# A graph network's edge loop: cycles of eight gathered groups and one picked group instead of sixteen and one

## The edit

- A cycle has 8 gathered steps in place of 16, and still one picked group; there are 108 cycles in place of 58, and 12 extra steps at the end in place of 14. Gathered steps go from 4 + 58 x 16 + 14 = 946 to 4 + 108 x 8 + 12 = 880, gathers from 2838 to 2640, picked groups from 57 to 107. The early tails stay, one in each of the first 16 cycles after the first.
- Every step holds a whole picking run (9 matmuls) in place of half a one (5 or 4); a semaphore of its own says that a run is done.
- A picked group's tail is spread over the two cycles after it, the bias rows of early and picked tails have a buffer each, and the masks are made for two tiles at a time.

```diff
 WIN = 48
 EPS = 1e-5
 PAD_NODE = 64
-PERIOD = 16
+PERIOD = 8
 BLOCKS = 9
 RUN_PARTS = (6, 5)
-RUN_BLOCKS = (5, 4)
 PARTS = sum(RUN_PARTS)
 LOW_BITS = 12
 SPLIT_BITS = 6
@@ -43,11 +42,11 @@
 LEAD_TILES = LEAD // ROUND * ROUND_TILES
 GATHER_TILES = PERIOD // ROUND * ROUND_TILES
 CYCLE_TILES = GATHER_TILES + TILES
-CYCLES = 58
-EXTRA = 14
+CYCLES = 108
+EXTRA = 12
 EXTRA_TILES = EXTRA // ROUND * ROUND_TILES
-PAD_TILES = 5
-COUNT_PIECES = PERIOD
+PAD_TILES = 7
+COUNT_PIECES = 2 * PERIOD
 ALL_TILES = EARLY * TILES + LEAD_TILES + CYCLES * CYCLE_TILES - TILES + EXTRA_TILES
 
 
...
                     if j == 0 and 0 < c <= EARLY:
-                        load_tail(c - 1 + it, (c - 1 + it) * TILES, step_summed(c - 1, 7, it) if c > 1 else None)
-                    if j == (6 if c <= EARLY else 0) and not first:
-                        load_tail(p_group(c - 1, it), p_tile(c - 1, it), step_summed(c, 1, it) if c <= EARLY else step_summed(c - 1, 7, it))
+                        load_tail(c - 1 + it, (c - 1 + it) * TILES, step_summed(c - 1, 6, it) if c > 1 else None)
+                    if j == 4 and not first:
+                        load_tail(p_group(c - 1, it), p_tile(c - 1, it),
+                                  step_summed(c, 2, it) if c <= EARLY else step_summed(c - 1, 6, it))
...
@@ -688,8 +687,8 @@
 
             def pick(r, c, it):
                 n, t, q = c + it, r // 2, r % 2
-                act.wait_ge(summed, step_summed(c, 2 * r + 2, it))
-                act.wait_ge(p_mask_ready, n + 1)
+                act.wait_ge(p_run_done, n * runs + r + 1)
+                act.wait_ge(p_mask_ready, 2 * n + t // 2 + 1)
                 if q == 0 and (t >= 2 or c):
                     act.wait_ge(p_h_ready, n * TILES + t - 1)
                 act.sem_inc(waited)
...
-                    if j == 1 and not first:
+                    if j == 0 and not first:
                         pick(runs - 1, c - 1, it)
-                    if j % 2 and 1 < j < PERIOD and not final:
-                        pick((j - 3) // 2, c, it)
+                    if 0 < j < PERIOD and not final:
+                        pick(j - 1, c, it)
                     if (k - 3) % FOLD == FOLD - 1:
                         copy_sums(k - 3, it)
-                    if j == 10 and not first:
+                    if j == 2 and c >= 2 or j == 6 and 0 < c <= EARLY or j == PERIOD + 2:
                         copy_sums_tail(k - 3, it)
...
-                    if j == 0 and 0 < c <= EARLY:
-                        keep_tail_h(place_e(c - 1, it), step_summed(c - 1, PERIOD - 1, it))
-                    if j == 2 and 0 < c <= EARLY:
-                        rectify_tail(step_summed(c, 1, it))
-                    if j == 6 and not first:
-                        keep_tail_h(place_p(c - 1, it), step_summed(c, 5, it))
+                    if j == 1 and 0 < c <= EARLY:
+                        keep_tail_h(place_e(c - 1, it), step_summed(c, 0, it))
+                    if j == 3 and 0 < c <= EARLY:
+                        rectify_tail(step_summed(c, 2, it), 0)
+                    if j == 5 and not first:
+                        keep_tail_h(place_p(c - 1, it), step_summed(c, 4, it))
+                    if j == 7 and not first:
+                        rectify_tail(step_summed(c, 6, it), 1)
...
@@ -1041,25 +1038,25 @@
                 if t == 0:
                     dve.wait_ge(p_key_in, 16 * (n + 1))
                 if t >= 2 or c:
-                    dve.wait_ge(summed, step_summed(c, 4 * t - 4, it))
+                    dve.wait_ge(p_run_done, n * runs + 2 * (t - 1))
                 else:
                     dve.wait_ge(h_turned, chunks * units)
                 nc.vector.tensor_tensor(
                     p_hot[:, t % 2, :, :], p_key[:, t * P:(t + 1) * P].unsqueeze(1).to_broadcast([P, BLOCKS, P]),
                     key_iota_ps.unsqueeze(2).to_broadcast([P, BLOCKS, P]), ALU.is_equal).then_inc(p_hot_ready, 1)
...
-                    if j == 4 and not first:
+                    if j == 0 and not first:
+                        sum_picked(2, c - 1, it)
+                    if j == 2 and not first:
                         sum_picked(3, c - 1, it)
                         unpack_words(c - 1, it)
+                    if j in (4, 6) and not final:
+                        sum_picked((j - 4) // 2, c, it)
+                    make_hot(k, it)
+                    make_hot_t(k, it)
+                    if j == 1 and 0 < c <= EARLY:
+                        dst_hot_t_tail(c - 1 + it, place_e(c - 1, it), step_summed(c - 1, 6, it) if c > 1 else None)
+                    if j == 2 and 0 < c <= EARLY:
+                        dst_hot_tail((c - 1 + it) * TILES, step_summed(c, 0, it) if c > 1 else None)
                     if j == 5 and not first:
-                        dst_hot_t_tail(p_group(c - 1, it), place_p(c - 1, it), step_summed(c, 1, it) if c <= EARLY else step_summed(c - 1, 7, it))
-                    if j in (3, 7, 11) and not final:
-                        key_hot((j + 1) // 4, c, it)
-                    if j in (6, 10, 14) and not final:
-                        sum_picked((j - 6) // 4, c, it)
-                    if j == 0 and 0 < c <= EARLY:
-                        dst_hot_tail((c - 1 + it) * TILES, step_summed(c - 1, 9, it) if c > 1 else None)
+                        dst_hot_t_tail(p_group(c - 1, it), place_p(c - 1, it),
+                                       step_summed(c, 2, it) if c <= EARLY else step_summed(c - 1, 6, it))
                     if j == 6 and not first:
-                        dst_hot_tail(p_tile(c - 1, it), step_summed(c, 3, it) if c <= EARLY else step_summed(c - 1, 9, it))
+                        dst_hot_tail(p_tile(c - 1, it), step_summed(c, 4, it) if c <= EARLY else step_summed(c, 0, it))
+                    if j in (1, 3, 5) and not final:
+                        key_hot((j + 1) // 2, c, it)
                     if j == PERIOD - 1 and more:
                         key_hot(0, c + 1, it)
-                    make_hot(k, it)
-                    make_hot_t(k, it)
-                    ends_e = 0 < c <= EARLY
+                        part_masks(0, c + 1, it)
+                    if j == 2 and not final:
+                        part_masks(1, c, it)
+                    ends_e = 1 < c <= EARLY + 1
                     if k % FOLD == 0 and k >= 2 * FOLD:
                         if k == 2 * FOLD:
...
                             dve.wait_ge(xt_in, 64)
                         add_out(k - 7, it)
                     if k % FOLD == 1 and k >= 2 * FOLD:
                         after = None
-                        if not first and j == 13:
+                        if j == 1 and ends_e:
+                            after = place_e(c - 2, it)
+                        if j == 5 and c >= 2:
+                            after = place_p(c - 2, it)
+                        if j == PERIOD + 5:
                             after = place_p(c - 1, it)
-                        if ends_e and j == 9:
-                            after = place_e(c - 1, it)
                         add_out(k - 6, it, after)
-                    if j == 12 and not first:
+                    if j == 0 and ends_e:
+                        add_out_tail(c - 2 + it, step_summed(c - 1, 7, it), it, k - 7)
+                    if j == 4 and c >= 2:
+                        add_out_tail(p_group(c - 2, it), step_summed(c, 3, it), it, k - 7)
+                    if j == PERIOD + 4:
                         add_out_tail(p_group(c - 1, it), step_summed(c, 11, it), it, k - 7)
-                    if j == 8 and ends_e:
-                        add_out_tail(c - 1 + it, step_summed(c, 7, it), it, k - 7)
-                    if j == PERIOD - 1 and c < EARLY:
-                        dst_hot_t_tail(c + it, place_e(c, it), None if first else step_summed(c, 7, it))
...
@@ -1318,16 +1323,19 @@
                 if k == fetched - 1:
                     mm.then_inc(end_folded, 1)
 
-            def run_p(r, h, c, it):
+            def run_p(r, c, it):
                 n, t, q = c + it, r // 2, r % 2
-                if h == 0 and (r >= 2 or c):
+                if q == 0:
+                    pe.wait_ge(p_hot_ready, n * TILES + t + 1)
+                if r >= 2 or c:
                     pe.wait_ge(p_picked, n * runs + r - 1)
-                for i in range(RUN_BLOCKS[0] * h, RUN_BLOCKS[0] + RUN_BLOCKS[1] * h):
+                for i in range(BLOCKS):
                     first, m = i + RUN_PARTS[0] * BLOCKS * q, RUN_PARTS[q]
-                    nc.tensor.matmul(
+                    mm = nc.tensor.matmul(
                         ps_run[:, q, 0:m * words].rearrange("p (j w) -> p j w", j=m), p_hot[:, t % 2, i, :],
                         h_tab[:, first:first + BLOCKS * (m - 1) + 1:BLOCKS, :],
                         start=(i == 0), stop=(i == BLOCKS - 1))
+                mm.then_inc(p_run_done, 1)
 
...
@@ -1372,25 +1380,29 @@
                     make_z(k - 1, it)
```

(132 more changed lines are left out.)

## The program it belongs to

```python
h = jnp.maximum(_layernorm(x, axis=-1), 0.0)
x_i, x_j = h[dst], h[src]                      # 48 features each
tmp = jnp.concatenate([x_i, x_j, edge_attr], axis=1)   # 400000 x 128
hidden = jax.nn.relu(tmp @ W1 + b1)            # 128 wide
msg = hidden @ W2 + b2                         # 48 wide
out = x + jax.ops.segment_sum(msg, dst, num_segments=12500)
```

## Where the time went without the edit

| | before |
|---|---|
| median of 3 runs (lowest, highest) | 3659.81 us (3658.93, 3660.19) |
| the profiled execution's own time, its span | 3658.51 us, 3656.7 us |
| mean granted TensorE clock | 0.886 |
| PE busy | 3025.8 us (83%) |
| DVE busy | 2276.9 us (62%) |
| ACT busy | 1575.4 us (43%) |
| POOL busy | 2755.9 us (75%) |
| gathers (POOL, L558) | x2838, mean 944 ns, idle before them 866.7 us, of which 770.7 us "issue" |
| picking matmuls (PE, L1327) | x4104, mean 415 ns, busy 1165.5 us |
| `add_z` (DVE, L1020), `make_hot` (L995), `make_hot_t` (L1008) | x946 each; mean 554, 297, 610 ns |
| `key_hot` (DVE, L1047), `sum_picked` (L1069) | x228 each; mean 1344, 1056 ns |
| `pick` (ACT, L698) | x2508, busy 625.1 us |

### Profiler output for the unedited kernel

The page is one execution under the profiler, slowest core; times in us unless marked ns, Lnnn a source line. Parts: engine busy times, 40 slices in busy tenths (PEclk is TensorE's granted clock), DMA queues, the critical chain, the costliest instruction groups (busy, mean ns, idle before and its releaser), DMA issues.

```text
span 3656.7 us, 87220 instructions
## 1 busy us (share of the span) xinstructions
PE 3025.8 (83%) x18452; PEld 2737.9 (75%) x18452; DVE 2276.9 (62%) x6092; ACT 1575.4 (43%) x6025; POOL 2755.9 (75%) x2916
## 2 busy tenths in 40 slices
PE   6688889888888888888887788888788888888787
PEld 6687878787778877777877677777677877777677
DVE  8666666666666666666656566666666666656653
ACT  6344444444444444444444444444444444444432
POOL 7777777777777777777777777777777777777776
PEclk9988898888988799899889998989998889898975
DMA  9533343443333333333333333333333333333334
GB/s 278 113 102 104 101 106 100 105 104 102 105 101 102 99 102 97 102 98 102 95 103 97 101 96 101 98 103 99 98 102 97 102 95 103 96 104 96 102 94 102
DMA packets 310442, 384.87 MB, mean 105 GB/s; under 512 B 98901, under 2 KB 250262, under 8 KB 309239
## 3 DMA queue, kind: packets, MB, share of 16 engines
q0 software_dynamic: 92864, 187.75, 20.3%
q1 hardware_dynamic: 217238, 195.30, 19.0%
q10 hardware_dynamic: 208, 0.57, 0.1%
HBM read 366.25 MB, written 16.97 MB: 105 GB/s over the span
## 4 chain that ended last, share of the span: by engine, by line
PE 38%; DMA 23%; issue 13%; DVE 10%; POOL 9%; DVEq 4%; SPq 2%; ACT 1%; POOLq 0%; ACTq 0%
DMA gath<-b_table,idx 23%; PE ps L1299 13%; PE ps L1327 9%; POOL gath L558 8%; PE ps L1308 8%; DVE gath L1020 5%; DVEq L1023 2%; PE ps L1347 1%; DVE work L1069 1%; PE ps L1315 1%; PE ps L1316 1%; PE ps L1354 1%; PE ps L1273 1%; PE ps L1336 1%; DVE nodes L1036 1%
## 5 line engine op out<-in xcount | busy, mean ns | idle before, releaser
L558 POOL DMA_INDIRECT gath<-b_table,idx x2838 | 2678.4, 944 | 866.7 <-issue 770.7
L1299 PEld LDWEIGHTS ps<-rhs,lhs 96*128 96x128 f32 x5676 | 858.5, 219 | 810.8 <-issue 706.4
L1299 PE MATMUL ps<-rhs,lhs 96*128 96x128 f32 x5676 | 960.5, 313 | 598.8 <-DVE gath L1020 575.8
L1327 PE MATMUL ps<-h_tab,p_hot 128*128 128x480 f32 (+1 forms) x4104 | 1165.5, 415 | 0.0
L679 ACT ACTIVATE gath<-gath 128x384 f32<-128x384 f32 x946 | 494.5, 523 | 1519.1 <-DVE gath L1020 1518.4
L1020 DVE TENSOR_TENSOR gath<-ps,gath 128x384 f32<-128x384 f32 x946 | 524.3, 554 | 727.7 <-DMA gath<-b_table,idx 698.7
L1308 PE MATMUL ps<-onehot,gath 128*128 128x48 f32 x5676 | 833.1, 288 | 11.3 <-ACT gath L679 11.3
L1308 PEld LDWEIGHTS ps<-onehot,gath 128*128 128x128 f32 x5676 | 821.7, 216 | 17.7 <-ACT gath L679 11.8
L1327 PEld LDWEIGHTS ps<-h_tab,p_hot 128*128 128x128 f32 x4104 | 782.0, 211 | 41.9
L698 ACT ACTIVATE work<-ps,work 128x80 f32<-128x80 f32 x2508 | 625.1, 403 | 7.1 <-PE ps L1308 6.2
L1008 DVE TENSOR_SCALAR_CACHE_REDUCE lhs<-nodes 48x384 f32<-48x384 f32 x946 | 577.1, 610 | 44.7 <-issue 14.1
(11 more groups left out here) (127 smaller groups left out, 1284.9 us busy)
## 6 DMA issues: line engine op xcount, KB each, us to landing
nodes<-dst_row SPq DMA_DIRECT2D x946, 72.0 KB
lhs<-in_edge_t SPq DMA_DIRECT2D x946, 48.0 KB
gath<-b_table,idx POOLq DMA_INDIRECT x2838
rhs<-a_table SPq DMA_DIRECT2D x946, 24.0 KB
work<-key_row SPq DMA_DIRECT2D x57, 256.0 KB
nodes<-dst_row SPq DMA_DIRECT2D x73, 96.0 KB
work<-in_edge_t SPq DMA_DIRECT2D x146, 32.0 KB
b_table<-nodes SPq DMA_DIRECT2D x7, 512.0 KB, 3.7
```

The costliest lines, as they stand in the source:

```text
L558: pool.indirect_dma_start(gath[:, u, t, :], None, b_table, bass.IndirectOffsetOnAxis(ap=idx[:, v, t:t + 1], axis=0)).then_inc(gathered[u], 16)
L1299: mm = nc.tensor.matmul(ps_z[:, k % 2, t * P:(t + 1) * P], lhs[:, u, t * P:(t + 1) * P], rhs[:, u, :], start=True, stop=True)
L1327: nc.tensor.matmul(ps_run[:, q, 0:m * words].rearrange("p (j w) -> p j w", j=m), p_hot[:, t % 2, i, :], h_tab[:, first:first + BLOCKS * (m ...
```

## Measured

The kernel now needs 5.8% less time.

The changed kernel takes 3446.72 us (median of 4 runs, 3445.17 to 3448.04) against 3660.0 us before (3658.93 to 3661.03): ratio 0.9417, 95% interval 0.9405 to 0.9429. It is 213 us faster, 5.8%. The prediction had the direction, but not the size: 3605 us was forecast and the range ended at 3500.

A forecast was written before the change was run, and what follows sets the result against it. POOL's gathers bound the old loop; after, three engines level at 30.2 us a cycle. 91 cycles at 31, 16 at 33.5, first cycle 33, 20 last steps at 3.8, start 139: 3605 us, range 3500 to 3760.

The forecast's parts named there:

- What bounds the edge loop is POOL, a gather costs 1.245 us: Edge loop: POOL's gathers set the pace; removing 198 saves 246 us if POOL still does.
- Three engines come out level, about 30 us a cycle: Cycle of eight steps: POOL needs 29.9 us, PE (TensorE) 29.8, DVE (VectorE) 30.2, so no slack is left.
- VectorE was put at 30.2 us a cycle: VectorE's sum for a cycle: gathered steps, key and reduction, rest of the tail and idle before output adds, 30.2 us.
- The idle time before the output adds: Part of VectorE's cycle sum: around 0.8 us idle before each of four pairs of output adds.
- Plus about 0.8 us a cycle for lower-clock stretches: Added to the 30.2 us cycle: picking matmuls take 0.36 instead of 0.20 us at the lower clock, though more rarely.
- 20 last steps: End of the kernel: 20 steps at 3.8 us, counted as 76 us.
- The early cycles: The 16 cycles with early tails, which add 2.6 us to PE: 33.5 us each, 536 us together.
- the clock still falls as often, 3880 us: Rival: clock stays 0.886 on average, PE needs 33.6 us a cycle, 2.6 more, about 3880 us; no separate chance given.

## Afterwards

### Why the prediction was wrong

**The main cause of the outcome.** GpSimd's gathers set the pace before and after, at 1.245 us each. The change takes away 198 of 2838, worth 246 us, and 213 came out. In the cycles after the first sixteen the gathers go on at full pace, 241 in 300 us in both kernels, although each step now has nine picking matmuls on TensorE where it had four or five. Making the picking runs lighter there, seven or five matmuls, did not raise that rate. What is missing, 33 us, is lost mostly in the sixteen cycles that carry an extra tail on TensorE: they take 32.0 us in place of 29.9. With three quarters of that tail's matmuls left out in fifteen of them the kernel took 3427.6 us, 19 less.

**"What bounds the edge loop is POOL, a gather costs 1.245 us":** right, and unchanged after. The bound before was less solid than it looked, though: with 232 gathers taken out of the old schedule only 211 of 289 us came out.

**"Three engines come out level, about 30 us a cycle":** right for TensorE, wrong for VectorE. With two gathers in place of three the cycle fell from 29.9 to only 29.3 us, with TensorE busy all of it (29.8 was forecast). One more matmul in each run cost 116 us. VectorE was put at 30.2 us a cycle and is no wall: it is busy 24.5 us of one, and with the third gather gone and 417 us of VectorE's work taken away on top, 5 us more came out. Two things made it too large. The idle time before the output adds was carried over as if it were work, at 0.8 us a pair; it had been 41.1 us for 40 pairs (1.03 a pair) before and is 7.9 us after, 0.2 us a pair. And the mean durations of its instructions were added up, 27.2 us a cycle in the trace, although they overlap and keep it busy for only 24.5.

**"Plus about 0.8 us a cycle for lower-clock stretches":** this is the step that failed. The prediction argued rightly that these stretches come rarer when TensorE's gaps close, and then charged for them all the same. They did not come: the clock was 1.00 in every stretch looked at between 200 and 3300 us. And the cycles in the middle took POOL's 29.9 us, not 30.2 + 0.8 = 31. Of the error of 158 us, 90 x 0.8 = 72 us are the clock term, the largest, and 90 x 0.3 = 27 us the 30.2 that VectorE's sum had set.

**The rest of the error:** a cycle was counted twice. Besides the first and the 16 with early tails there are 90 in the middle and not 91, since the last one's steps were in the "20 last steps" already: 31 us. The early cycles took about 32.0 us and not 33.5: 16 x 1.5 = 24 us. 72 + 27 + 31 + 24 = 154 of 158 us.

**The way to the other side, "the clock still falls as often, 3880 us":** it did not happen, and the runs show why. In the kernel before, TensorE stood idle in most steps while it waited for VectorE's add, and a stretch at the lower clock came in the midst of such gaps:

```profile
2096.39 1.11 PE L1299 MATMUL ps<-rhs,lhs 96*128 96x128 f32 x6 [1.47 <-DVE gath L1020]
```

More work on TensorE closes these gaps, and the clock rises with it. The old kernel with each picking run done twice, so the new load on the old schedule, rose from 0.886 to 0.971 and lost only 23 us. The new kernel with one matmul of nine fell to 0.585 and took 3522 us, 75 more than with all nine; with five it held 0.950 and with seven 0.986, at 3428 and 3427 us. The Trainium skill has this as a rule (TensorE: Matmul & The Clock Gate, What's actually happening): "the default state is throttled, and activity releases the throttle". Taken alone it would have put no clock term into a loop in which the forecast had TensorE busy 29.8 of 30.2 us. These runs agree on the whole, but being occupied was not enough: with one matmul of nine TensorE was occupied 483 of 500 us and the granted clock stayed at 0.55.

**What did not belong to the forecast but holds the gain up:** the new signal at the end of a picking run. With ScalarE's pick waiting for the next step's sums, as before, the kernel took 3496 us: a quarter of the gain gone.

**Open:** with the extra tails lightened the kernel still takes 3427.6 us. Its gathers run from 98.6 to 3411.3 us, 27 us longer than 1.245 us each would take. About 12 of these are lost from 200 to 640 us, where POOL makes 344 gathers and 353 would fit; which wait holds them was not settled.

### What to carry to other kernels

Where one engine issues at a fixed price and others have slack, move work until the next engine stands just under it, and price that engine at the clock that it will have when loaded, not at the mean of today (0.886 before, 0.989 after). Idle time that an engine with slack shows before an instruction is no cost to carry over; only its busy time is, and that from the union of its instructions and not from their summed durations. With under 1 us a cycle to spare, a later semaphore or a longer loop body costs more than its own work: 50 us and 47 us here.

### What the runs showed of the hardware that was not expected

- Removing TensorE work made the kernel slower: 3447 us with nine matmuls a run, 3522 us with one, at clocks of 0.989 and 0.585. With one, PE was occupied 483 of 500 us at 0.55, and from about 180 us to the end no slice of 88 us had a mean clock of 0.7 or more.
- A loop body of three cycles stopped VectorE for about 5.5 us on each pass, with 269 packets in an instruction queue; with a body of one cycle it was 31 packets and no such stop. That the code is fetched again on each pass is the plainest reading.
- A chain of waits that names TensorE for 68% of the span, and 97% busy, did not mean that it set the pace. POOL did, with 241 gathers in 300 us, and seven matmuls in place of nine left that rate as it was.
